# Adding the rotary products of the query tiles in SBUF instead of in the transposes of TensorE

## The chip, the cores and the metric

The kernel runs on the 8 cores of one Trainium2 chip. Each core computes two of the sixteen sequences by itself; nothing is exchanged between cores. The metric is device microseconds of the slowest core. TensorE (PE in the profile) multiplies matrices and transposes, VectorE (DVE), ScalarE (ACT) and GpSimd (POOL) work on elements, SyncE (SP) issues the loads. SBUF is the working memory; TensorE writes only to the eight banks of PSUM, which GpSimd does not read here. Each engine runs its own list of instructions in order, and semaphores hold it where it needs another's result.

## What is computed

A block of grouped-query attention with rotary positions, a feed-forward layer, an RWKV block on the first step of its recurrence, and the feed-forward layer again, each on a layer-normed input and added to it. What matters here is the attention, cut:

```python
qkv = einsum('bsh,oh->bso', x, w_qkv)              # 16 query heads, 4 key heads, 4 value heads of 128
q, k = layernorm(q, qn_g, qn_b), layernorm(k, kn_g, kn_b)
q = q * cos + rotate_half(q) * sin                 # rotate_half([a, b]) = [-b, a]
k = k * cos + rotate_half(k) * sin
scores = einsum('bhqd,bhkd->bhqk', q, k) / sqrt(128)
weights = softmax(where(causal, -inf, scores))
x = x + einsum('bsd,od->bso', einsum('bhqk,bhkd->bhqd', weights, v), w_o)
```

## The kernel before

**Tiles.** Attention runs over eight tiles t, each one key-value head (with its four query heads) of one sequence. A tile has three parts u: u = 0 and u = 1 are the first and second 128 query rows of four heads (128x512), u = 2 is keys and values (two 128x128 blocks of each). A stage is named with both, so turnq.3.1 is stage turnq of tile 3, part 1.

**From projection to scores.** `project` (TensorE) puts a part into one of two PSUM banks; `square` (ScalarE) sums its squares; `power` (GpSimd) makes ve and then rstd of them; `normalise` (ScalarE) writes qn. The next project into that bank waits for this. Layer norm's gain and bias and the rotary factors are folded into three tables: tabA (cosine), tabB (sine) and tabC (the bias after rotation). `first` (line 399) writes m1 = qn * tabA, `second` (line 407) writes m2 = qn * tabB with its halves exchanged; VectorE or GpSimd does either. `turnq` (`turn_qk`, line 560) then transposes tabC, m1 and m2 of each head onto the same PSUM bank, so that the sum of the three is formed there: 3 x 4 transposes for a query part, 3 x 2 for the key part. `qhi` (ScalarE) and `qlo` (VectorE) split the result into a rounded and a remaining part, since each product of two fp32 matrices is made of three matmuls (`products`, line 195).

**From scores on.** `scores` (TensorE), `maxima` (VectorE), `exps` (ScalarE, with the row sums), `rinv` and `norm` (VectorE), `turnp` (transposes of the probabilities on TensorE), `phi`/`plo` (the split), `sums` (times v), `ohi`/`olo`, `out` (times w_o) and `add`. At the end of attention the feed-forward layer begins: `fxhat`, `fturn`, `fxhi`, then per eighth `up` (TensorE), `silu` (ScalarE), `gate` (VectorE), `hhi`/`hlo`, `down` (TensorE). `wghi`/`wglo`, `wohi`/`wolo`, `fwhi`/`fwlo` and `rwhi`/`rwlo` split the weights of projection, output, feed-forward and RWKV. `warm` is a run of matmuls on zeros that only occupies TensorE.

**What sets the order.** Four tables, TENSOR_ORDER, SCALAR_ORDER, GPSIMD_ORDER and VECTOR_ORDER (lines 95 to 181), list the stages of each engine; an engine's program is its table. A stage named in both of the last two tables' set SHARED goes to the engine in whose table it stands. SyncE issues the loads in the order of its code; those of the RWKV weights (rw_raw, line 512) wait until all turnq are done, as their memory is that of attention tiles.

**RWKV.** Per sequence s: `ryhat`, `rturn`, `diff`, `mix`, `proj`, then the gates `gr`, `ge`, the stage `o` with its rounded part (`ohat`) and its rest (`orest`), `rout`, and `ry` (y, needed by `yadd`). They hang on each other, mostly through VectorE.

Of the kernel before, what the change touches and what calls it, by code (L numbers as in the profile page):

```python
# [89 lines left out]
def stages_of(text):  # L90
# [5 lines left out]
    warm.11 turnx.0 warm.11 project.0.0 warm.2 project.0.1 warm.2 warm.9 turnx.1 project.0.2 warm.5 project.1.0  # L96
    turnq.0.0 turnq.0.1 project.1.1 turnq.0.2 warm.2 project.1.2 warm.7 scores.0.0 scores.0.1 project.2.0
    project.2.1 turnp.0.0 scores.0.2 turnq.1.0 turnq.1.1 project.2.2 turnq.1.2 sums.0.0 project.3.0 scores.1.0
    scores.1.1 turnp.0.1 turnp.0.2 project.3.1 turnq.2.0 scores.1.2 turnq.2.1 turnq.2.2 project.3.2 sums.0.1
    project.4.0 turnp.1.0 turnp.1.1 scores.2.0 scores.2.1 turnp.1.2 out.0 project.4.1 turnq.3.0 scores.2.2  # L100
    turnq.3.1 sums.1.0 project.4.2 turnq.3.2 sums.1.1 scores.3.0 project.5.0 scores.3.1 turnp.2.0 turnp.2.1
    turnp.2.2 out.1 scores.3.2 turnq.4.0 turnq.4.1 project.5.1 turnq.4.2 project.5.2 sums.2.0 sums.2.1 turnp.3.0
    scores.4.0 turnp.3.1 project.6.0 turnp.3.2 scores.4.1 project.6.1 turnq.5.0 scores.4.2 out.2 sums.3.0
    turnq.5.1 project.6.2 turnq.5.2 turnp.4.0 sums.3.1 project.7.0 scores.5.0 turnp.4.1 scores.5.1 turnp.4.2
    out.3 project.7.1 sums.4.0 scores.5.2 sums.4.1 turnq.6.0 project.7.2 turnq.6.1 turnq.6.2 turnp.5.0 out.4
    turnp.5.1 turnp.5.2 scores.6.0 sums.5.0 scores.6.1 sums.5.1 scores.6.2 turnq.7.0 turnq.7.1 turnq.7.2 out.5
    turnp.6.0 turnp.6.1 turnp.6.2 scores.7.0 scores.7.1 fturn.0 sums.6.0 sums.6.1 up.0.0 up.0.1 scores.7.2
    turnp.7.0 out.6 up.0.2 turnp.7.1 turnp.7.2 sums.7.0 down.0.0 up.0.3 sums.7.1 down.0.1 up.0.4 out.7 up.0.5
    down.0.2 down.0.3 up.0.6 down.0.4 fturn.1 up.0.7 down.0.5 up.1.0 down.0.6 up.1.1 down.0.7 up.1.2 down.1.0
    up.1.3 down.1.1 rturn.0.0 up.1.4 down.1.2 up.1.5 down.1.3 up.1.6 down.1.4 up.1.7 down.1.5 proj.0.0 down.1.6  # L110
# [6 lines left out]
""")
SCALAR_ORDER = stages_of("""
    wgsum.0.1 wghi.0.0 wghi.0.1 xhi.0 wghi.1.0 square.0.0 wohi.0 square.0.1 normalise.0.0 wghi.1.1 xhi.1
    normalise.0.1 square.0.2 wohi.1 wghi.2.0 vhi.0 square.1.0 normalise.0.2 fwhi.0 qhi.0.0 normalise.1.0 fwhi.1  # L120
    qhi.0.1 qhi.0.2 square.1.1 square.1.2 fwhi.2 vhi.1 normalise.1.1 normalise.1.2 exps.0.0 square.2.0 fwhi.3
    phi.0.0 square.2.1 normalise.2.0 exps.0.1 qhi.1.0 qhi.1.1 normalise.2.1 exps.0.2 qhi.1.2 wghi.2.1 square.2.2
    ohi.0.0 vhi.2 square.3.0 normalise.2.2 phi.0.1 phi.0.2 exps.1.0 square.3.1 normalise.3.0 qhi.2.0 exps.1.1
    qhi.2.1 qhi.2.2 normalise.3.1 exps.1.2 ohi.0.1 square.3.2 square.4.0 phi.1.0 phi.1.1 vhi.3 phi.1.2
    normalise.3.2 fwhi.4 wghi.3.0 normalise.4.0 exps.2.0 square.4.1 qhi.3.0 exps.2.1 qhi.3.1 wghi.3.1 ohi.1.0
    square.4.2 qhi.3.2 normalise.4.1 ohi.1.1 exps.2.2 vhi.4 phi.2.0 exps.3.0 phi.2.1 phi.2.2 square.5.0
    normalise.4.2 qhi.4.0 qhi.4.1 normalise.5.0 square.5.1 qhi.4.2 exps.3.1 exps.3.2 ohi.2.0 normalise.5.1
    phi.3.0 square.5.2 ohi.2.1 vhi.5 normalise.5.2 square.6.0 wohi.2 exps.4.0 normalise.6.0 phi.3.1 phi.3.2
    square.6.1 qhi.5.0 ohi.3.0 exps.4.1 qhi.5.1 normalise.6.1 qhi.5.2 exps.4.2 ohi.3.1 square.6.2 vhi.6 phi.4.0
    phi.4.1 normalise.6.2 phi.4.2 square.7.0 exps.5.0 exps.5.1 square.7.1 ohi.4.0 normalise.7.0 exps.5.2 ohi.4.1  # L130
    qhi.6.0 square.7.2 normalise.7.1 qhi.6.1 vhi.7 qhi.6.2 wohi.3 normalise.7.2 phi.5.0 phi.5.1 phi.5.2 exps.6.0
    fwhi.5 ohi.5.0 exps.6.1 ohi.5.1 qhi.7.0 exps.6.2 qhi.7.1 qhi.7.2 phi.6.0 rwhi.0 phi.6.1 phi.6.2 rwhi.1
    fxhi.0 ohi.6.0 exps.7.0 silu.0.0 ohi.6.1 silu.0.1 rwhi.2 exps.7.1 exps.7.2 phi.7.0 hhi.0.0 phi.7.1 silu.0.2
    hhi.0.1 phi.7.2 rwhi.3 ohi.7.0 silu.0.3 hhi.0.2 ohi.7.1 silu.0.4 rwhi.4 hhi.0.3 hhi.0.4 silu.0.5 hhi.0.5
    rwhi.5 silu.0.6 fxhi.1 hhi.0.6 rwhi.6 silu.0.7 silu.1.0 hhi.0.7 hhi.1.0 silu.1.1 hhi.1.1 silu.1.2 silu.1.3
    hhi.1.2 hhi.1.3 silu.1.4 rshift.0.0 hhi.1.4 silu.1.5 silu.1.6 hhi.1.5 mixhi.0.0 mixhi.0.1 mixhi.0.2 hhi.1.6
    silu.1.7 hhi.1.7 wexp.0 rtanh.0 rshift.1.0 ohat.0 mixhi.1.0 mixhi.1.1 mixhi.1.2 rshift.0.1 wexp.1 mixhi.0.3
    rtanh.1 ksilu.0.0 ohat.1 mixhi.0.4 ksilu.0.1 ksilu.0.2 khi.0.0 khi.0.1 khi.0.2 ctanh.0 ksilu.0.3 khi.0.3
    rshift.1.1 mixhi.1.3 ksilu.1.0 mixhi.1.4 ksilu.1.1 khi.1.0 ksilu.1.2 khi.1.1 fxhi.2 khi.1.2 ksilu.1.3
    silu.2.0 silu.2.1 khi.1.3 hhi.2.0 ctanh.1 silu.2.2 hhi.2.1 silu.2.3 hhi.2.2 silu.2.4 hhi.2.3 hhi.2.4  # L140
    silu.2.5 hhi.2.5 silu.2.6 fxhi.3 silu.2.7 hhi.2.6 silu.3.0 hhi.2.7 hhi.3.0 silu.3.1 silu.3.2 hhi.3.1
    silu.3.3 hhi.3.2 hhi.3.3 silu.3.4 silu.3.5 hhi.3.4 silu.3.6 hhi.3.5 silu.3.7 hhi.3.6 hhi.3.7
""")
GPSIMD_ORDER = stages_of("""
    lnroot.0 wglo.0.1 lnroot.1 power.0.0 power.0.1 first.0.0 power.0.2 second.0.1 power.1.0 second.0.2 power.1.1
    power.1.2 second.1.0 power.2.0 power.2.1 fwlo.3 first.2.1 power.2.2 power.3.0 power.3.1 first.3.1 power.3.2
    second.3.1 power.4.0 power.4.1 first.4.1 power.4.2 power.5.0 power.5.1 second.5.1 power.5.2 power.6.0
    power.6.1 power.6.2 power.7.0 power.7.1 second.7.0 power.7.2 second.7.1 fwlo.5 froot.0 froot.1 hlo.0.4
    hlo.1.0 rwlo.2 rroot.0.0 rroot.0.1 rroot.1.0 rroot.1.1 mixlo.1.0 yroot.0 mixlo.1.2 mixlo.0.4 klo.0.0 yroot.1
    froot.2 klo.1.2 froot.3 hlo.3.3 hlo.3.4 hlo.3.5  # L150
""")
VECTOR_ORDER = stages_of("""
# [1092 lines left out]
```

## Time and profile before

| | us |
|---|---|
| median of 3 runs (284.62 to 285.45) | 284.85 |
| the profiled execution's own time | 284.59 |
| its span, first to last instruction, slowest core (core 4) | 282.8 |
| spans of the other cores | 281.4 to 282.7 |
| busy in it: TensorE, weight loads, VectorE, ScalarE, GpSimd | 267.8, 242.1, 212.6, 183.6, 81.0 |

The times of the profile count from the first instruction of core 4. In its tables a line such as L575 is a line of the kernel, "bank<-ident,m" is output<-inputs with the numbers of buffers left out (so m is m1 or m2), and the busy time of a matmul reaches to its modelled end, so that matmuls in a row overlap. PEclk is the granted clock of TensorE, 1.00 being its higher level.

### The profile page before, as it was taken

The page shows a single profiled execution, that of the slowest core. Times are in us where ns is not written, and L with a number is a line of the kernel's source. Part 1 is how long each engine was busy: PE and PEld are TensorE (multiplying, and loading weights), DVE is VectorE, ACT ScalarE, POOL GpSimd, SP SyncE. Part 2 cuts the span into 40 slices and gives each one's busy share as a digit, 9 for nine tenths or more (in the row PEclk, how much of TensorE's full clock was granted, in tenths as well). Part 3 has the DMA queues.
Part 4 walks back from the last instruction along what each step waited for, and adds up shares of the span by engine and source line. Part 5 has one row for each costly group of instructions (what it writes and reads, how often), then busy time and mean ns, then how long its engine had stood idle before and what let it go on. Part 6 is the DMA issues. An engine that isn't in the chain of part 4 may idle for free.

```text
span 282.8 us, 5627 instructions; the slowest of 8 cores (281.4 to 282.8 us)
## 1 busy us (share of the span) xinstructions
PE 267.8 (95%) x1998; PEld 242.1 (86%) x2001; DVE 212.6 (75%) x443; ACT 183.6 (65%) x595; POOL 81.0 (29%) x94
## 2 busy tenths in 40 slices
...
GB/s 142 314 320 307 66 63 2 1 2 0 3 1 74 3 0 3 38 38 0 0 218 269 0 2 2 0 2 0 0 0 3 1 2 0 2 0 2 37 2 37
DMA packets 5291, 13.87 MB, mean 49 GB/s; under 512 B 656, under 2 KB 1936, under 8 KB 5264
## 3 DMA queue, kind: packets, MB, share of 16 engines
...
q8 instruction: 16, 0.26, 0.4%
...
## 4 chain that ended last, share of the span: by engine, by line
PE 67%; ACT 10%; DVE 8%; DMA 5%; POOL 5%; issue 3%; SPq 1%; POOLq 0%; ACTq 0%; DVEq 0%
PE bank L199 56%; PE bank L575 6%; PE bank L602 3%; DMA rw_raw<-w_rwkv 3%; DMA wg_raw<-w_group 2%; POOL rstd L926 2%; ACT sq L787 2%; ACT qn L808 2%; ACT probs L833 2%; POOL ve L924 1%; PE bank L588 1%; PE bank L540 1%; ACT L847 1%; DVE qT_lo L1004 1%; ACT qn L754 1%
## 5 line engine op out<-in xcount | busy, mean ns | idle before, releaser
L199 PE MATMUL bank<-xT_hi,fw_hi 128*128 128x256 f32 x128 | 36.3, 283 | 0.2 <-DVE xT_lo L1073 0.2
L199 PE MATMUL bank<-xT_lo,fw_hi 128*128 128x256 f32 x128 | 35.9, 280 | 0.0
L199 PE MATMUL bank<-xT_hi,fw_lo 128*128 128x256 f32 x128 | 35.8, 280 | 0.0
L833 ACT ACTIVATE probs<-bank,negmax 128x128 f32<-128x128 f32 (+1 forms) x64 | 27.0, 459 | 2.3 <-DVE negmax L1032 2.0
L847 ACT ACTIVATE f_h<-bank 128x256 f32<-128x256 f32 x32 | 12.3, 384 | 23.5 <-PE bank L199 21.2
L808 ACT ACTIVATE qn<-bank,rstd 128x128 f32<-128x128 f32 x80 | 24.2, 419 | 2.4 <-POOL rstd L926 1.1
L926 POOL TENSOR_TENSOR rstd<-ve,half 128x4 f32<-128x4 f32 (+1 forms) x24 | 24.5, 1019 | 1.9
L924 POOL TENSOR_TENSOR ve<-ssum,deps 128x4 f32<-128x4 f32 (+1 forms) x24 | 11.6, 483 | 46.0 <-ACT sq L787 46.0
L199 PEld LDWEIGHTS bank<-xT_hi,fw_hi 128*128 128x128 f32 x128 | 24.1, 188 | 0.6 <-DVE xT_lo L1073 0.6
L1079 DVE TENSOR_TENSOR f_h<-f_h,bank 128x256 f32<-128x256 f32 x32 | 13.3, 417 | 14.9 <-ACT f_h L847 14.8
L199 PEld LDWEIGHTS bank<-xT_hi,fw_lo 128*128 128x128 f32 x128 | 24.1, 189 | 0.0
L199 PEld LDWEIGHTS bank<-xT_lo,fw_hi 128*128 128x128 f32 x128 | 24.1, 188 | 0.0
L199 PE MATMUL bank<-wg_hi,xT_hi 128*128 128x512 f32 (+1 forms) x64 | 23.2, 362 | 0.8 <-POOL wg_lo L423 0.5
L852 ACT CAST f_h_hi<-f_h 128x256 fp32r<-128x256 f32 x32 | 13.0, 406 | 16.4 <-PE bank L199 12.5
L787 ACT ACTIVATE sq<-bank 128x128 bf16<-128x128 f32 x80 | 22.1, 326 | 1.2 <-PE bank L199 1.2
L575 PE MATMUL bank<-ident,m 128*128 128x128 f32 x160 | 21.6, 273 | 0.7 <-POOL m L417 0.7
L199 PE MATMUL bank<-wg_hi,xT_lo 128*128 128x512 f32 (+1 forms) x64 | 21.6, 338 | 0.0
L199 PE MATMUL bank<-wg_lo,xT_hi 128*128 128x512 f32 (+1 forms) x64 | 21.5, 336 | 0.0
L776 ACT CAST pT_hi<-bank 128x512 fp32r<-128x512 f32 x24 | 14.0, 612 | 10.9 <-PE bank L602 10.7
L739 PE MATMUL bank<-idle 128*128 128x512 bf16 x62 | 19.2, 458 | 1.5 <-POOL deps L943 1.3
L199 PE MATMUL bank<-qT_hi 128*128 128x128 f32 (+1 forms) x64 | 20.2, 316 | 0.0
L787 ACT ACTIVATION_READ_ACCUMULATOR sq<-bank 128x1 f32 x80 | 19.4, 257 | 0.0
...
## 6 DMA issues: line engine op xcount, KB each, us to landing
...
```

Source lines behind the costliest of these rows:

```text
L199: mm = pe.matmul(out, lhs[a], rhs[b], start=first and n == 0, stop=last and n == 2, skip_group_check=True)
L575: return pe.matmul(o, src, ident[:, :], start=clear, stop=False, is_transpose=True, skip_group_check=True)
L739: pe.matmul(G[0][:, :] if tail else W[:, :], idle[:, 0:P], idle[:, :], start=True, stop=True, skip_group_check=True)
L776: act.copy(dst, turn_bank(use)[:, 0:width]).then_inc(turned_hi[use[0]], 1)
L787: a = act.activation(sq[:, u, h * D:(h + 1) * D], bank[:, at:at + D], ACT.Square, accum_out=ssum[:, u, h:h + 1])
L808: a = act.activation(qn[:, u, h * D:(h + 1) * D], bank[:, at:at + D], ACT.Copy, scale=rstd[:, u, h:h + 1])
L833: a = act.activation(probs[:, u, h * keys:(h + 1) * keys], bank[:, h * keys:(h + 1) * keys], ACT.Exp, bias=negmax[:, r:r + 1], accum_out=r ...
L847: act.activation(f_h[:, t % 2, :], G[t % 2][:, 0:SEQ], ACT.Silu).then_inc(silu, 1)
L852: act.copy(f_hs[0][:, d % 2, :], f_h[:, d % 2, :]).then_inc(h_hi, 1)
L924: pool.tensor_tensor(ve[:, u, 0:n], ssum[:, u, 0:n], deps[:, 0:n], ALU.add).then_inc(var_ready, 1)
L926: pool.tensor_tensor(rstd[:, u, 0:n], ve[:, u, 0:n], half[:, 0:n], ALU.pow).then_inc(rstd_ready, 1)
L1079: dve.tensor_tensor(h, h, G[t % 2][:, SEQ:2 * SEQ], ALU.mult).then_inc(h_made, 1)
```

## The change

Two new stages can stand in the tables of VectorE and GpSimd: `rotate` writes m1 = m1 + m2 in SBUF, and `biased` adds tabC to m2. The tables of this kernel hold `rotate` for all sixteen query parts (14 on VectorE, 2.1 and 7.0 on GpSimd), for no key part, and `biased` for none. For a part with `rotate`, turnq transposes tabC and m1 alone, and the transposes of tabC no longer wait for `first`. `second` of the next tile waits for the part's `rotate` and no longer for its turnq, as m2 is read by nothing else.

```diff
 SHARED = (..., "tables", "first",
-          "second")
+          "second", "biased", "rotate")
...
+BIASED, ROTATED = ({stage[1:] for stage in VECTOR_ORDER + GPSIMD_ORDER if stage[0] == kind} for kind in ("biased", "rotate"))
...
-        def rope_ready(eng, t, u):
+        def rope_ready(eng, t, u, sums=False):
             eng.wait_ge(qn_ready, U * t + u + 1)
-            after(eng, turned["turnq"], U * (t - 1) + u + 1)
             if t == 0:
                 eng.wait_ge(*split("tables", u // 2))
+            elif sums and (t - 1, u) in ROTATED:
+                eng.wait_ge(*split("rotate", t - 1, u))
+            else:
+                eng.wait_ge(turned["turnq"], U * (t - 1) + u + 1)
...
         def second(eng, t, u):
-            rope_ready(eng, t, u)
+            rope_ready(eng, t, u, True)
...
+        def rotate(eng, t, u):
+            eng.wait_ge(*split("first", t, u))
+            eng.wait_ge(*split("biased" if (t, u) in BIASED else "second", t, u))
+            n = QC if u < 2 else NB * D
+            eng.tensor_tensor(m1[:, u, 0:n], m1[:, u, 0:n], m2[:, u, 0:n], ALU.add).then_inc(split("rotate", t, u)[0], 1)
...
                 def turn_qk(t, u):
-                    pe.wait_ge(*split("first", t, u))
                     bank = take_turn_bank(("turnq", t, u))
                     heads = range(REP if u < 2 else NB)
-                    for h in heads:
-                        turn_onto(bank[:, h * P:(h + 1) * P], tabC[:, 0, u, :] if u < 2 else tabC[:, 1, h, :], h == 0)
-                    for h in heads:
-                        turn_onto(bank[:, h * P:(h + 1) * P], m1[:, u, h * D:(h + 1) * D], False)
-                    pe.wait_ge(*split("second", t, u))
-                    for h in heads:
-                        mm = turn_onto(bank[:, h * P:(h + 1) * P], m2[:, u, h * D:(h + 1) * D], False)
+                    sources = [(m1, u, "rotate" if (t, u) in ROTATED else "first")]
+                    if (t, u) not in ROTATED:
+                        sources.append((m2, u, "biased" if (t, u) in BIASED else "second"))
+                    clear = True
+                    if (t, u) not in BIASED:
+                        if t == 0:
+                            pe.wait_ge(*split("tables", u // 2))
+                        for h in heads:
+                            mm = turn_onto(bank[:, h * P:(h + 1) * P], tabC[:, 0, u, :] if u < 2 else tabC[:, 1, h, :], h == 0)
+                        clear = False
+                    for m, row, kind in sources:
+                        pe.wait_ge(*split(kind, t, u))
+                        for h in heads:
+                            mm = turn_onto(bank[:, h * P:(h + 1) * P], m[:, row, h * D:(h + 1) * D], clear and h == 0)
+                        clear = False
                     mm.then_inc(turned["turnq"], 1)
```

All four order tables are written anew. TensorE's and ScalarE's hold the same stages in another order. Between VectorE and GpSimd shared stages change sides: to GpSimd go first 1.2, 2.0, 3.0, 4.0, 4.2, 5.2, 6.0 and 6.2, second 0.0, 2.0, 2.1, 2.2, 3.0, 3.2, 4.1, 6.0 and 7.2, wolo.2, wolo.3 and fwlo.1; to VectorE go first 0.0 and 4.1, second 0.1, 0.2, 5.1 and 7.1, and fwlo.3; after attention some low parts of the feed-forward and RWKV layers (hlo, klo, mixlo, rwlo) change sides too. One line of a table, as an example:

```diff
 GPSIMD_ORDER = stages_of("""
...
-    power.1.2 second.1.0 power.2.0 power.2.1 fwlo.3 first.2.1 power.2.2 power.3.0 power.3.1 first.3.1 power.3.2
...
+    second.1.0 first.1.2 power.2.0 power.2.1 second.2.0 first.2.1 first.2.0 power.2.2 second.2.1 second.2.2
```

On TensorE, turnq.2.0 and the start of scores.1.2 before (tabC, m1 and m2 are sources of transposes, x4 is their number):

```order
L575 MATMUL bank2<-ident,tabC 128x128 x4
L575 MATMUL bank2<-ident,m1 128x128 x4
L575 MATMUL bank2<-ident,m2 128x128 x4
L588 MATMUL bank6<-low 128x2x128
L199 MATMUL bank6<-qT_hi 128x256
L199 MATMUL bank6<-qT_lo,qT_hi 128x256
L199 MATMUL bank6<-qT_hi,qT_lo 128x256
```

The same place in the changed kernel, where line 606 is the transpose of turnq:

```order
L606 MATMUL bank2<-ident,tabC 128x128 x4
L606 MATMUL bank2<-ident,m1 128x128 x4
L619 MATMUL bank6<-low 128x2x128
L203 MATMUL bank6<-qT_hi 128x256
L203 MATMUL bank6<-qT_lo,qT_hi 128x256
L203 MATMUL bank6<-qT_hi,qT_lo 128x256
```

The four transposes of m2 are gone; the other query parts change in the same way.

On GpSimd, tiles 2 and 3 before, from power.2.1 on (ve and rstd are one power, fw_lo is fwlo.3, m1 is first.2.1):

```order
L924 TENSOR_TENSOR ve<-ssum,deps 128x4
L926 TENSOR_TENSOR rstd<-ve,half 128x4
L433 TENSOR_TENSOR fw_lo<-fw_raw,fw_hi 128x1024
L403 TENSOR_TENSOR m1<-qn,tabA 128x512
L924 TENSOR_TENSOR ve<-ssum,deps 128x2
L926 TENSOR_TENSOR rstd<-ve,half 128x2
L924 TENSOR_TENSOR ve<-ssum,deps 128x4
L926 TENSOR_TENSOR rstd<-ve,half 128x4
L924 TENSOR_TENSOR ve<-ssum,deps 128x4
L926 TENSOR_TENSOR rstd<-ve,half 128x4
```

The same place in the changed kernel, from power.2.1 on (m2 from tabB is second, m1 from tabA is first, m1 from m1 and m2 is rotate.2.1):

```order
L955 TENSOR_TENSOR ve<-ssum,deps 128x4
L957 TENSOR_TENSOR rstd<-ve,half 128x4
L426 TENSOR_TENSOR m2<-qn,tabB 128x4x2x64
L412 TENSOR_TENSOR m1<-qn,tabA 128x512 x2
L955 TENSOR_TENSOR ve<-ssum,deps 128x2
L957 TENSOR_TENSOR rstd<-ve,half 128x2
L426 TENSOR_TENSOR m2<-qn,tabB 128x4x2x64
L426 TENSOR_TENSOR m2<-qn,tabB 128x2x2x64
L955 TENSOR_TENSOR ve<-ssum,deps 128x4
L957 TENSOR_TENSOR rstd<-ve,half 128x4
L441 TENSOR_TENSOR m1<-m1,m2 128x512
```

The weight split fwlo.3 has left this place; second.2.0 and first.2.0 now stand ahead of power.2.2, two second and then the add rotate.2.1 on either side of power.3.0.

On ScalarE, the end of attention before, from rwhi.1 on (probs is exps, f_h from a bank is silu, oT_hi is ohi, xT0_hi is fxhi.0, ACT_TABLE_LOAD loads the table of a function):

```order
L771 CAST rw_hi<-rw_raw 128x1024
L841 CAST xT0_hi<-bank1 128x512
L776 CAST oT_hi<-bank4 128x512
L833 ACTIVATE probs,rowsum<-bank6,negmax 128x128 x4
L847 ACT_TABLE_LOAD
L847 ACTIVATE f_h<-bank0 128x256
L776 CAST oT_hi<-bank2 128x512
L847 ACTIVATE f_h<-bank1 128x256
L771 CAST rw_hi<-rw_raw 128x1024
L833 ACT_TABLE_LOAD
L833 ACTIVATE probs,rowsum<-bank5,negmax 128x256 x2
L833 ACTIVATE probs,rowsum<-bank6,negmax 128x256 x2
```

The same place in the changed kernel, from ohi.6.0 on:

```order
L807 CAST oT_hi<-bank4 128x512
L864 ACTIVATE probs,rowsum<-bank6,negmax 128x128 x4
L807 CAST oT_hi<-bank2 128x512
L878 ACT_TABLE_LOAD
L878 ACTIVATE f_h<-bank0 128x256
L864 ACT_TABLE_LOAD
L864 ACTIVATE probs,rowsum<-bank5,negmax 128x256 x2
L878 ACT_TABLE_LOAD
L878 ACTIVATE f_h<-bank1 128x256
L883 CAST f_h_hi<-f_h 128x256
L864 ACT_TABLE_LOAD
L864 ACTIVATE probs,rowsum<-bank6,negmax 128x256 x2
```

silu.0.0 and silu.0.1 now stand between the parts of exps.7, with a table load at each change of function; rwhi.1 and rwhi.2 stand behind exps.7.2.

On TensorE the same place changes from "turnp.7.0 out.6 up.0.2 turnp.7.1 turnp.7.2 sums.7.0 down.0.0 up.0.3 sums.7.1 down.0.1" to "up.0.2 turnp.7.0 out.6 turnp.7.1 turnp.7.2 sums.7.0 down.0.0 down.0.1 up.0.3 sums.7.1". On VectorE, ry.1 moves from between o.0 and diff.1.0 to behind o.1.

## Rows read from the trace of the kernel before

**Rows 1.** Table of stages, core 4; each engine's busy us (instructions).

```profile
core 4: us, PE busy (x) PEld busy (x) DVE busy (x) ACT busy (x) POOL busy (x), PEclk, DMA share, GB/s
20.00:47.00 27.00, 25.98 (x178) 22.14 (x177) 23.91 (x41) 26.27 (x102) 19.61 (x19) 1.00 0.39 131
47.00:60.00 13.00, 12.83 (x94) 11.63 (x94) 12.54 (x23) 12.37 (x56) 6.60 (x8) 1.00 0.00 1
60.00:125.00 65.00, 64.98 (x485) 59.84 (x484) 55.42 (x95) 52.92 (x218) 20.53 (x28) 1.00 0.06 18
...
140.00:165.00 25.00, 23.42 (x176) 21.14 (x175) 18.15 (x38) 18.86 (x42) 0.69 (x1) 1.00 0.48 138
165.00:198.00 33.00, 33.00 (x279) 32.91 (x278) 27.05 (x68) 16.35 (x37) 6.02 (x6) 1.00 0.00 1
```

**Rows 2.** Chain that ended last: start us, us, what.

```profile
47.35 0.39 PE bank L588
...
68.56 1.31 PE bank L575 x12
...
123.67 1.44 PE bank L199 x12
...
136.87 3.29 PE bank L575 x30
...
154.61 1.28 ACT L833
...
158.08 1.24 DVE probs L1045
...
203.98 0.64 DVE y L989 x2
```

**Rows 3.** TensorE's waits, 47 to 140 us: us in total, times, longest.

```profile
PE bank L602 <- DVE qT_lo L1004: 0.2, 1, 0.2
```

**Rows 4.** Groups by form: out<-in xcount | busy us, mean ns | idle before.

```profile
L575 PE MATMUL bank<-ident,m 128*128 128x128 f32 x160 | 21.6, 273 | 0.7 <-POOL m L417 0.7
...
L417 POOL TENSOR_TENSOR m<-qn,tabB 128x512 f32<-128x512 f32 x6 | 8.2, 1373 | 4.2 <-ACT qn L808 2.3 <-PE bank L575 1.8
...
L417 DVE TENSOR_TENSOR m<-qn,tabB 128x512 f32<-128x512 f32 x10 | 6.8, 681 | 0.0
...
L771 ACT CAST rw_hi<-rw_raw 128x1024 fp32r<-128x1024 f32 x6 | 6.3, 1049 | 1.7 <-DMA rw_raw<-w_rwkv 1.7
...
L428 DVE TENSOR_TENSOR wo_lo<-wo_raw,wo_hi 128x1024 fp32r<-128x1024 f32 x4 | 5.3, 1322 | 0.2 <-ACT wo_hi L763 0.2
...
L433 POOL TENSOR_TENSOR fw_lo<-fw_raw,fw_hi 128x1024 fp32r<-128x1024 f32 x2 | 4.8, 2384 | 7.1 <-ACT fw_hi L767 7.1
...
L417 DVE TENSOR_TENSOR m<-qn,tabB 128x256 f32<-128x256 f32 x7 | 2.9, 413 | 0.8 <-ACT qn L808 0.8
...
L417 POOL TENSOR_TENSOR m<-qn,tabB 128x256 f32<-128x256 f32 x1 | 1.4, 1352 | 0.0
```

**Rows 5.** Timeline, GpSimd and VectorE: start us, us, engine, operation.

```profile
44.02 2.39 POOL L433 TENSOR_TENSOR fw_lo<-fw_raw,fw_hi 128x1024 fp32r<-128x1024 f32 x1
...
45.68 1.27 DVE L403 TENSOR_TENSOR m<-qn,tabA 128x512 f32<-128x512 f32 x1
...
116.98 1.21 DVE L433 TENSOR_TENSOR fw_lo<-fw_raw,fw_hi 128x1024 fp32r<-128x1024 f32 x1
...
117.05 1.21 POOL L924 TENSOR_TENSOR ve<-ssum,deps 128x4 f32<-128x4 f32 x1 [3.69 <-ACT sq L787]
...
118.33 1.01 POOL L926 TENSOR_TENSOR rstd<-ve,half 128x4 f32<-128x4 f32 x1
...
119.05 0.68 DVE L417 TENSOR_TENSOR m<-qn,tabB 128x512 f32<-128x512 f32 x1
```

**Rows 6.** GpSimd's ve: ns min/median/max, first and last start.

```profile
L924 POOL TENSOR_TENSOR ve<-ssum,deps x24: 189/201/1207, 17.5 to 125.8; 128x4 f32<-128x4 f32 x16, 128x2 f32<-128x2 f32 x8
```

**Rows 7.** Timeline of ScalarE, the table load.

```profile
154.61 1.28 ACT L833 ACT_TABLE_LOAD   x1
```

More of the change, by code:

```diff
@@ L95 @@
 TENSOR_ORDER = stages_of("""
[L96 to L110, printed above, removed]
```

155 lines of the change are left out of this document (90 added, 65 removed).

## The prediction

> **What bounds the kernel now.** I read the stage table first. From 47 to 125 us TensorE is busy for 77.8 of 78 us at granted clock 1.00 (2.4 GHz), with VectorE and ScalarE close behind: 12.54 and 12.37 of 13 us from 47 to 60, 55.4 and 52.9 of 65 us after that [rows 1]. A high TensorE share alone proves nothing, as ends of matmuls are modelled, so I looked at the chain that ended last and at TensorE's waits. From scores.1.0 at 47.35 us the chain is TensorE piece after piece, turnq.3.0 at 68.56 and a run of projections at 123.67 among them [rows 2]; and from 47 to 140 us TensorE waits for another engine once, for 0.2 us [rows 3]. That stretch is bound by TensorE's own instructions. Ahead of it, from 20 to 47 us, ScalarE is busy for 26.27 of 27 us [rows 1] and the chain changes engine every microsecond: there TensorE is only one of several. From 140 to 165 us TensorE is short of work by 25 - 23.4 = 1.6 us [rows 1], and the chain passes ScalarE's table load at 154.61 and VectorE's probs at 158.08 [rows 2]. Later, in the RWKV stage, the chain leaves TensorE for a serial piece of VectorE, the two y at 203.98 among it [rows 2].
>
> **What is removed.** Each query tile's turnq loses its four transposes of m2: 12 become 8, and the key tile keeps 6. Over 16 query tiles 64 transposes go. The grouped row gives each 273 ns [rows 4], but that is its latency; the chain gives what the stream pays: 1.31 us for the 12 of turnq.3.0, or 0.109 us each [rows 2]. So 64 x 0.109 = 7.0 us leave TensorE's program, not 17.5.
>
> Tiles 2 to 7 run inside the bound stretch: 48 x 0.109 = 5.2 us. I count all of it, as a gain of 5.2, and charge new waits apart, below. Tiles 0 and 1 run ahead of 47 us: 16 x 0.109 = 1.7 us, of which between nothing and all reaches the end. ScalarE has 0.7 us of idle time in that stretch [rows 1] and its work is the same; VectorE gets four adds more there. ScalarE's order helps a little, since exps.0.2 now stands behind qhi.1.2, on which scores.1.0 waits. I take 0.4.
>
> **What is added.** Sixteen adds of m1 and m2, 128x512: 14 on VectorE, 2 on GpSimd. The trace has no such add; the nearest row is VectorE's product with tabB of the same shape and the same two SBUF operands, 0.68 us [rows 4], so 14 x 0.68 = 9.5 us for VectorE. In exchange five 512-wide and six 256-wide products (net) go to GpSimd, 5 x 0.68 + 6 x 0.41 = 5.9 us, and two wo_lo, 2 x 1.32 = 2.6 us [rows 4]. VectorE's load therefore grows by 1.0 us only. GpSimd's grows: seven more 512-wide operations at 1.37, six 256-wide ones between half of that and the one row of 1.35 (I take 0.8), two of 128x1024 at 2.38 [rows 4]: 9.6 + 4.8 + 4.8 = 19 us, on top of 27.1 us busy between 47 and 125 and 19.6 between 20 and 47 [rows 1].
>
> The add is a new step between the products and turnq: 0.68 us of latency per query tile. What hides it: the four bias transposes no longer wait for `first` and run meanwhile (0.44 us), and TensorE's order has other stages between. Behind the wait on VectorE's queue stand the qlo, plo and maxima that TensorE needs next. On GpSimd, `power` now stands behind products: power.2.2 behind second.2.0, first.2.1 and first.2.0. ScalarE's normalise waits for it, then the bank of project.3.1. In return `second` of the next tile waits only for the add, no longer for turnq.
>
> The price of these new waits on TensorE lies between nothing (it waits 0.2 us in 93 now [rows 3]) and all of the 5.2. The nearest row is the one attention stretch in which TensorE does wait, 140 to 165 us, with 1.6 us [rows 1]. I take a loss of 1.6.
>
> The trace has a row that speaks against moving work to GpSimd. At 45.68 us VectorE's product takes 1.27 us in place of 0.68 while GpSimd's fw_lo runs from 44.02 to 46.41; at 117.05 GpSimd's ve takes 1.21 us beside VectorE's fw_lo [rows 5], against a median of 0.20 [rows 6]. But the product at 119.05 beside rstd keeps its 0.68 [rows 5].
> The Trainium skill, page "SBUF — State Buffer", section "Who interferes with whom", says why: an instruction of VectorE with two SBUF inputs and one of GpSimd that reads SBUF cannot run together, and the later one is held until the other ends. By that rule the first two rows agree, and the third fits only if rstd reads little; read strictly it makes the second rival below.
>
> **The order around the end of attention.** ScalarE's table load takes 1.28 us [rows 7]. Before, it is paid three times there, since silu.0.0 and silu.0.1 stand together. Now silu.0.0 stands between exps.7.0 and exps.7.1, and silu.0.1 ahead of exps.7.2: two loads more, 2 x 1.28 = 2.6 us, ahead of the last softmax. In exchange rwhi.1 and rwhi.2, 2 x 1.05 = 2.1 us [rows 4], now stand behind it. So exps.7.2 comes about 0.5 us later, counted from the last turnq; and up.0.2 no longer stands between out.6 and turnp.7.1, so TensorE will idle some 2 us ahead of turnp.7.1. That is not all lost: up.0.0 can start about one rw_hi earlier, 1.05 us, as xT_hi no longer queues behind rwhi.1, and down.0.1 now fills the place ahead of sums.7.1, whose pT_lo TensorE awaits now. Bounds: a gain of 1.6 (all that TensorE is short of there) and a loss of 2.6 (both loads unhidden). I take 0. The rw_raw loads still wait for the last turnq, so they move with it.
>
> In the RWKV stage ry.1 moves on VectorE from between o.0 and diff.1.0 to behind o.1: its 0.64 us leave the chain [rows 2]. Bounds 0 and 0.64; I take a gain of 0.6, since TensorE has nothing else there. The rest after 165 us (which engine does which low part, places of up and down) is covered by a TensorE busy for 33 of 33 us from 165 to 198 [rows 1]; I take nothing for it.
>
> **Sum.** Against the profiled execution's own 284.59 us (span 282.8 us and 1.8 us around it), which is 0.26 us below the median of 284.85: -5.2 - 0.4 + 1.6 + 0 - 0.6 = -4.6 us, so 280.0 us.
>
> **The rivals.**
> *The table loads are paid in full.* If the last softmax really ends the wait, and nothing of the moved work fills the gap, 2.6 us are added: 282.6 us. For it: the chain passes through that load and probs [rows 2]. Against it: the two rw_hi that leave. Chance 0.12.
> *VectorE and GpSimd hold each other up.* 13 more wide operations on GpSimd (24 for 11); if each costs VectorE what the one at 45.68 cost, 0.6 us, that is 7.8 us on an engine that is 68.0 us busy in the 78 from 47 to 125 [rows 1], which the change wants to make 74. VectorE would want 75.8 us with no gap at all, and some waits: 3 us are given back, 283.0 us. For it: [rows 5]. Against it: VectorE's ten 512-wide tabB products average 0.681 us [rows 4], so none of them was held for long. Chance 0.12.
> *Slower: GpSimd's queue becomes the bound.* GpSimd takes its queue in order, and one 512-wide product takes 1.37 us [rows 4]. If one such product stands, unhidden, ahead of each tile's last rstd, TensorE's project of the next tile waits 1.4 us per tile. The change loses from the point at which a tile's new waits pass 8 x 0.109 = 0.87 us. Six tiles at 1.4 us are 8.4: -5.2 - 0.4 - 0.6 + 8.4 = +2.2, 286.8 us. For it: for tile 2 GpSimd has four 512-wide products, one 256-wide, an add and three pairs of ve and rstd almost back to back. Against it: between 60 and 125 us it is busy for only 20.5 of 65 us [rows 1]. Chance 0.11.
>
> **How the numbers follow.** My forecast, 277 to 282 us with 280.0 its middle, has 0.62; better than 277, which would take the 1.6 of waits, all of tiles 0 and 1 and the gap at 140 to 165, has 0.03; the rivals have 0.12, 0.12 and 0.11. A measurement of this kernel can tell about 0.3%, 0.85 us, from no change, so faster means below 284.0. Faster: 0.62 + 0.03 + 0.12 + most of the second rival, 0.07 = 0.84; within 0.3%: the rest of that one, 0.05; slower: 0.11. The range runs from 277.0 to 284.0; above it lies 0.16, below it 0.03.
>
> **What would show it.** Right: turnq's group with m (m1 and m2) falls from 160 to 96 transposes, tabC stays at 80; TensorE's waits between 47 us and the last turnq stay below 2 us; the last turnq ends near 136 us instead of 140.2 (136.87 + 3.29 [rows 2]); ScalarE has 8 table loads for 6; TensorE waits some 2 us for probs at turnp.7.1. The forecast is wrong if the chain ahead of the last turnq passes through POOL rstd or the adds again and again, if VectorE's products and adds average well over 0.68 us, or if the stretch from the last turnq to the first down grows by more than 2 us.

## The result and the profile after

The changed kernel takes 281.78 us in the median against 284.85 us before, a ratio of 0.9882 with a 95% interval of 0.9856 to 0.9907: faster by about 3.1 us. Medians here and below are of all executions, a few of which ran in the chip's slower state, while ratios and intervals leave those out (the other three of the changed kernel have a median of 281.64 us). The forecast was 280.0 us, with a range of 277.0 to 284.0. The slowest core's span fell from 282.8 to 279.9 us, on core 4 both times.

The table of stages of the changed kernel, core 4 (engine busy us, granted clock), answers to [rows 1]:

```profile
core 4: us, PE busy (x) PEld busy (x) DVE busy (x) ACT busy (x) POOL busy (x), PEclk, DMA share, GB/s
20.00:47.00 27.00, 25.94 (x167) 20.75 (x166) 25.30 (x43) 26.56 (x106) 20.76 (x21) 1.00 0.41 138
47.00:60.00 13.00, 11.87 (x87) 10.37 (x86) 11.99 (x19) 11.58 (x53) 12.47 (x14) 1.00 0.00 1
60.00:121.00 61.00, 61.00 (x447) 55.88 (x447) 55.88 (x96) 52.11 (x211) 30.97 (x33) 1.00 0.06 19
...
136.00:161.00 25.00, 22.39 (x165) 21.07 (x164) 17.29 (x37) 20.76 (x43) 4.05 (x3) 0.93 0.42 138
161.00:194.00 33.00, 33.00 (x275) 32.71 (x274) 25.05 (x64) 17.55 (x39) 7.95 (x8) 1.00 0.00 1
```

TensorE is still the bound from 60 us to the last turnq at 135.5 us. Two stretches stand out: 47 to 60 us, where GpSimd is now busy for 12.47 of 13 us and TensorE for 11.87 only, and 136 to 161 us, where TensorE is short of 2.6 us and its mean granted clock is 0.93. TensorE's waits of the changed kernel between 47 and 165 us name both places (us in total, times, longest); [rows 3] and the last steps of [rows 2] are their counterparts:

```profile
PE bank L633 <- DVE probs L1076: 2.6, 1, 2.6
PE bank L606 <- DVE pT_lo L1035: 0.9, 1, 0.9
PE bank L606 <- POOL m L441: 0.2, 1, 0.2
```

Groups of the changed kernel by form (L606 is turnq's transpose, L441 the add, L426 and L412 the products with tabB and tabA, L878 silu, L864 exps), beside [rows 4]:

```profile
L606 PE MATMUL bank<-ident,m 128*128 128x128 f32 x96 | 14.5, 274 | 0.2 <-POOL m L441 0.2
...
L606 PE MATMUL bank<-ident,tabC 128*128 128x128 f32 x80 | 12.8, 274 | 0.9 <-DVE pT_lo L1035 0.9
L441 DVE TENSOR_TENSOR m<-m 128x512 f32<-128x512 f32 x14 | 9.9, 711 | 0.2
...
L878 ACT ACT_TABLE_LOAD x3 | 3.8, 1283 | 0.1
L441 POOL TENSOR_TENSOR m<-m 128x512 f32<-128x512 f32 x2 | 2.6, 1286 | 0.0
L864 ACT ACT_TABLE_LOAD x2 | 2.6, 1283 | 0.0
```

The transposes of m1 and m2 fell from 160 to 96, those of tabC stayed at 80. VectorE pays 0.711 us for an add instead of the 0.68 taken. With three loads elsewhere there are eight table loads instead of six.

The span of core 4 divides as follows. The last turnq ends at 135.46 us instead of 140.16 [rows 2]: -4.7. From there to the first transpose of fturn.1 it takes 36.86 us instead of 35.20: +1.7. From fturn.1 to the end it takes 107.6 instead of 107.4: +0.1. The sum is -2.9. The loss between the last turnq and fturn.1 is this piece of the chain of the changed kernel (start us, us, what):

```profile
143.81 0.98 ACT probs L864 x5
...
145.82 1.28 ACT L878
...
147.52 1.28 ACT L864
...
149.85 1.28 ACT L878
...
151.84 1.28 ACT L864
...
154.40 1.24 DVE probs L1076
...
155.68 1.97 PE bank L633 x8
```

Four table loads stand on the path to turnp.7.1, where before there were two (at 151.22 and, in [rows 2], at 154.61 us). And the eight transposes of turnp.7.1 and turnp.7.2 take 1.97 us on the chain, though a transpose costs 0.109 us. The stage table by smaller windows says why: after the wait the granted clock of core 4 is at its lower level (1.2 GHz); core 0 waits as long at the same place and keeps its clock (first row core 4, second row core 0):

```profile
155.70:159.10 3.40, 3.40 (x13) 3.11 (x14) 3.01 (x5) 2.81 (x5) 0.00 (x0) 0.51 0.00 0
```

```profile
157.00:160.40 3.40, 3.40 (x27) 3.27 (x28) 3.01 (x5) 2.80 (x5) 0.00 (x0) 1.00 0.00 0
```

Five cores (1 to 5) fell there, three (0, 6, 7) did not. From the last turnq to fturn.1 the five take 36.6 to 36.9 us, the three 35.3. So the fall costs about 1.5 us.

### The profile page after: what moved, and what is told of

Same layout as the page of the kernel before. It is cut to its first block, busy times and chain, and to the rows that moved or that the text cites. A ratio compares the mean times of both kernels' runs of the same rounds, so it can differ in the third digit from the quotient of the medians.

```text
span 279.9 us, 5515 instructions; the slowest of 8 cores (277.4 to 279.9 us)
## 1 busy us (share of the span) xinstructions
PE 261.8 (94%) x1937; PEld 236.8 (85%) x1937; DVE 215.2 (77%) x447; ACT 187.1 (67%) x597; POOL 98.2 (35%) x106
## 4 chain that ended last, share of the span: by engine, by line
PE 70%; ACT 12%; DVE 7%; POOL 5%; issue 3%; DMA 2%; SPq 0%; ACTq 0%; POOLq 0%; DVEq 0%
PE bank L203 60%; PE bank L606 5%; PE bank L633 4%; ACT sq L818 3%; DMA wg_raw<-w_group 2%; ACT qn L839 2%; ACT probs L864 2%; PE bank L564 1%; DVE wg_raw L995 1%; POOL rstd L957 1%; ACT wg_hi L790 1%; PE bank L619 1%; ACT L864 1%; ACT L878 1%; DVE probs L1076 1%
## 5 line engine op out<-in xcount | busy, mean ns | idle before, releaser
L878 ACT ACTIVATE f_h<-bank 128x256 f32<-128x256 f32 x32 | 12.3, 384 | 29.4 <-PE bank L203 24.2
L957 POOL TENSOR_TENSOR rstd<-ve,half 128x4 f32<-128x4 f32 (+1 forms) x24 | 27.1, 1130 | 1.9
L864 ACT ACTIVATE probs<-bank,negmax 128x128 f32<-128x128 f32 (+1 forms) x64 | 26.9, 456 | 0.6 <-DVE negmax L1063 0.4
L955 POOL TENSOR_TENSOR ve<-ssum,deps 128x4 f32<-128x4 f32 (+1 forms) x24 | 8.7, 362 | 36.9 <-ACT sq L818 36.9
L203 PE MATMUL bank<-fw_hi,f_h_hi 128*128 128x256 f32 x64 | 18.4, 287 | 0.3 <-DVE f_h_lo L484 0.3
L203 PE MATMUL bank<-wo_hi,oT_hi 128*128 128x256 f32 x64 | 18.4, 287 | 0.0
```

The costliest lines, as they stand in the source:

```text
L203: mm = pe.matmul(out, lhs[a], rhs[b], start=first and n == 0, stop=last and n == 2, skip_group_check=True)
L864: a = act.activation(probs[:, u, h * keys:(h + 1) * keys], bank[:, h * keys:(h + 1) * keys], ACT.Exp, bias=negmax[:, r:r + 1], accum_out=r ...
L878: act.activation(f_h[:, t % 2, :], G[t % 2][:, 0:SEQ], ACT.Silu).then_inc(silu, 1)
L955: pool.tensor_tensor(ve[:, u, 0:n], ssum[:, u, 0:n], deps[:, 0:n], ALU.add).then_inc(var_ready, 1)
L957: pool.tensor_tensor(rstd[:, u, 0:n], ve[:, u, 0:n], half[:, 0:n], ALU.pow).then_inc(rstd_ready, 1)
```

## The experiments

Times are medians; each ratio is to the kernel before, measured on the same chip, with its 95% interval. "Last turnq" is its end, median of the eight cores: 140.2 us before, 135.3 after. From the start of scores.1.0 to there TensorE does the same work in all these kernels, but for the transposes taken away: that takes 92.8 us on every core before, and in the changed kernel 87.0 us on cores 1, 3 and 5 and 88.7 on the other five.

**The end of attention: e1_silu_pair and e4_before_interleaved.** One takes the two loads out of the changed kernel, the other puts them into the kernel before.

```diff
 e1, ScalarE:
-ohi.6.1 silu.0.0 exps.7.1 silu.0.1 hhi.0.0 exps.7.2 phi.7.0 rwhi.1
+ohi.6.1 silu.0.0 silu.0.1 exps.7.1 exps.7.2 hhi.0.0 phi.7.0 rwhi.1
 e1, VectorE:
-hlo.0.0 gate.0.1 rinv.7.1 norm.7.1 plo.7.0
+gate.0.1 rinv.7.1 norm.7.1 hlo.0.0 plo.7.0
 e4, ScalarE (kernel before):
-silu.0.0 ohi.6.1 silu.0.1 rwhi.2 exps.7.1 exps.7.2
+silu.0.0 ohi.6.1 rwhi.2 exps.7.1 silu.0.1 exps.7.2
```

> The changed kernel with one edit at the end of attention: silu.0.0 and silu.0.1 stand together ahead of exps.7.1 (hhi.0.0 and hlo.0.0 move behind the last softmax), so that two of its eight table loads go (8 -> 6). Theory (the two loads of 1.28 us make TensorE wait 2.76 us ahead of turnp.7.1, and the granted clock falls behind that wait): the wait falls below 0.5 us, no stretch at half clock near 155 us, the last turnq to fturn.1 shrinks from 37.0 to 33-34.5 us, and the time is 277.5 to 279.3 us. Rival (TensorE is short of work there anyway: the rounding of weights or the split of the probabilities ends the wait next): 281.0 to 281.8 us.

Measured: 278.75 us, ratio 0.9773 (0.9754 to 0.9792). TensorE's table of stages, core 4 of e1, from the last turnq to fturn.1:

```profile
135.40:150.00 14.60, 14.60 (x117) 13.75 (x116) 11.42 (x27) 11.91 (x29) 3.40 (x2) 1.00 0.76 235
150.00:158.00 8.00, 8.00 (x64) 7.55 (x63) 6.16 (x11) 6.66 (x16) 0.17 (x1) 1.00 0.01 2
158.00:168.30 10.30, 10.30 (x85) 10.10 (x84) 7.99 (x20) 6.59 (x13) 1.27 (x2) 1.00 0.01 2
```

No gap, no fall on any core, and 32.8 us from the last turnq to fturn.1 on all eight. Against the three cores of the changed kernel that kept their clock (35.3) this is 2.5 us: the two loads, 2 x 1.28, were paid in full, or nearly, as the edit also moves hhi.0.0 (0.30 us on the chain) behind the last softmax. Against the kernel before (34.2 to 35.2 us) it is 1.4 to 2.4 us better, with the same work on TensorE: the rest of the new order there is a gain, which the loads hid.

> The kernel before with one edit: silu.0.1 moves from ahead of exps.7.1 to between exps.7.1 and exps.7.2, which costs two more table loads (6 -> 8); nothing else is touched, the transposes stay at 12. Theory (the loads are paid): TensorE's wait ahead of turnp.7.1 grows from 0.26 to about 2.8 us, the granted clock falls behind it, 287.2 to 289.2 us. Rival (loads hidden beside TensorE's own work): 284.5 to 285.3 us.

Measured: 288.78 us, ratio 1.0124 (1.0103 to 1.0144), 3.8 us slower than before. Its wait ahead of turnp.7.1 (slowest core):

```profile
PE bank L602 <- DVE probs L1045: 3.1, 1, 3.1
```

The interval to fturn.1 grows from 34.2 to 35.2 us to 37.4 to 38.9. The clock fell on seven cores and not on core 6. From the start of turnp.7.1 to fturn.1 core 6 takes 16.0 us, as all cores of the kernel before do, and the seven take 16.5 to 16.7; in the changed kernel the same stretch takes 15.1 us without the fall and 16.4 to 16.7 with it. So here the fall costs 0.4 to 0.6 us instead of 1.5: core 6 waits 0.7 us for a pT_lo in this stretch, core 0 does not. The same interleaving costs 3.8 us in this kernel and 3.0 in the changed one.

**The clock alone: e5_idle.**

```diff
                 def turn_probs(t, u):
-                    pe.wait_ge(p_ready, NB * t + min(u, 1) + 1)
                     bank = take_turn_bank(("turnp", t, u))
+                    if (t, u) == (NT - 1, 1):
+                        for _ in range(11):
+                            pe.matmul(bank[:, :], idle[:, 0:P], idle[:, :], start=True, stop=True, skip_group_check=True)
+                    pe.wait_ge(p_ready, NB * t + min(u, 1) + 1)
```

> The changed kernel with eleven matmuls on zeros (128x512) ahead of TensorE's wait at turnp.7.1, on the bank that turnp.7.1 then overwrites; the orders stay. It leaves the wait and takes the fall of the granted clock away. Theory (the fall has a price of its own; in the changed kernel the stretch from turnp.7.1 to the first rturn wait takes 50.0 us on core 4, which falls, and 48.5 us on cores 0 and 6, which don't): no core at half clock between 150 and 165 us, that stretch 48.5 us on all eight cores, and 0 to 1.6 us off the time, 280.2 to 281.8 us, as the slowest core then may be one that didn't fall. Rival (the clock doesn't matter there, the stretch waits for ScalarE and VectorE): the stretch stays near 50 us on most cores, 281.3 to 282.3 us.

Measured: 280.95 us, ratio 0.9858 (0.9831 to 0.9884). No core fell, and all eight take 35.3 us from the last turnq to fturn.1, what the three unfallen cores of the changed kernel take; the wait is still there, 0.2 us of it visible behind the idle matmuls. So the fall cost 1.5 us on each core that had it, apart from the wait. The runs e2 and e7 below, which keep the wait, show it too: it fell on four and on two cores, and from turnp.7.1 to fturn.1 these take 1.4 to 1.6 us longer than the others. In the time of the slowest core this shows less: the interval overlaps with that of the changed kernel.

**Orders and adds apart: e2_orders_only, e3_adds_only, e10_narrow_adds, e9_old_pe_act.**

```diff
 e2, VectorE and GpSimd (all sixteen):
-... first.0.0 rotate.0.0 wglo.2.0 vlo.0 rotate.0.1 wglo.1.0 ...
+... first.0.0 wglo.2.0 vlo.0 wglo.1.0 ...
 e3, VectorE of the kernel before (all sixteen on VectorE):
-... second.2.1 maxima.1.0 ... second.3.0 maxima.2.1 second.3.2 ...
+... second.2.1 rotate.2.1 maxima.1.0 ... second.3.0 rotate.3.0 maxima.2.1 second.3.2 rotate.3.1 ...
 e10, on top of e3:
-            n = QC if u < 2 else NB * D
+            n = 16
```

> The changed kernel without its sixteen adds: turnq transposes tabC, m1 and m2 again (160 transposes of m), all four orders stay as in the changed kernel. Theory (TensorE pays 0.109 us for each of 64 transposes, and the adds cost some 0.9 us of new waits): last turnq 4.5 to 6.5 us later than in the changed kernel, 286.3 to 288.5 us, slower than the kernel before, since the interleaved table loads stay. Rival (the new orders make the gain, and the adds cost what they save): 281 to 282.5 us.

Measured: 287.89 us, ratio 1.0077 (1.0051 to 1.0103). Last turnq at 139.9 us, 4.6 us behind the changed kernel and level with the kernel before. From scores.1.0 to there all cores take 92.0 us, 5.0 more than cores 1, 3 and 5 of the changed kernel, for 48 transposes: 0.104 us each. The gain up to the last turnq is the adds'; the new orders alone give nothing there, and the loads at the end of attention then make the kernel slower than before.

> The orders of the kernel before with the sixteen adds put into VectorE's alone, each behind the later of its two products; nothing else is moved. Theory (the transposes are what counts, but VectorE gets 10.9 us more without giving products to GpSimd, and is 12.5 of 13 us busy between 47 and 60 us): last turnq 3 to 4.5 us earlier than before, the end of attention as before, 280.3 to 282.3 us. Rival 1 (VectorE becomes the bound, the new division between VectorE and GpSimd is needed): within 1 us of the kernel before, 284 to 286 us. Rival 2 (the new division costs more than it gives): below 280 us.

Measured: 292.46 us, ratio 1.0261 (1.0244 to 1.0279): 7.5 us slower than before, outside every expectation. Last turnq at 147.3 us. The timelines of GpSimd and VectorE (e3, core 4) and the row of TensorE that follows show the largest wait, which all eight cores have:

```profile
43.88 2.88 POOL L455 TENSOR_TENSOR fw_lo<-fw_raw,fw_hi 128x1024 fp32r<-128x1024 f32 x1
```

```profile
44.44 2.87 DVE L424 TENSOR_TENSOR m<-qn,tabB 128x512 f32<-128x512 f32 x1
```

```profile
48.77 0.77 PE L201 MATMUL bank<-pT_hi,v_hi 128*128 128x512 f32 x1 [2.79 <-DVE qT_lo L1033]
```

VectorE's product of 0.68 us starts 0.56 us behind GpSimd's weight split and ends 0.55 us behind its end. It was held for its whole length; the qlo behind it is 2.2 us late, TensorE waits 2.8 us, and the clock falls (mean 0.87 from 47 to 60 us). In the kernel before this product ran from 42.49 us, ahead of the split, and the next one met only the last 0.7 us of it [rows 5]. The four adds ahead of it had moved it to 44.44, just behind the start of the split. The Trainium skill, page "SBUF — State Buffer", section "Who interferes with whom", has it so: the one that comes first keeps the shared ports for its whole instruction, and the other waits. By that rule the product should end one product's length, 0.68 us, behind the split; here it is 0.55. What else TensorE loses ahead of the last turnq lies in smaller waits, among them 1.7 us for adds and 1.3 us for a `first`.

> e3_adds_only with its sixteen adds cut from 128x512 to 128x16 (the rest of each sum is left out); places and waits stay. It asks whether the 7.5 us that e3_adds_only lost come from VectorE's load or from where the adds stand. Theory A (load: sixteen adds of 0.69 us on an engine that was 12.5 of 13 us busy): VectorE gets about 0.1 us for each add, the time falls to 279.5 to 283 us, under the kernel before. Theory B (places: VectorE and TensorE wait for the add's two inputs, whatever its width): 288 us or more.

Measured: 287.57 us, ratio 1.0086 (1.0055 to 1.0116); last turnq at 142.1 us; an add takes 0.29 us. Neither theory alone: 4.9 of the 7.5 us came with the width of the adds (VectorE's load, and what it is held beside), and 2.7 us stay with adds of 0.29 us at the same places. TensorE was 7.0 us of transposes lighter all the while, so what is left of the adds, and where they stand, still cost more than the transposes gave.

For the fourth run, only part of the tables is old:

```diff
 e9, TensorE up to scores.7.1 and ScalarE up to exps.7.0:
-... scores.1.2 turnq.2.1 project.3.2 turnq.2.2 sums.0.1 scores.2.0 turnp.1.0 ...
+... scores.1.2 turnq.2.1 turnq.2.2 project.3.2 sums.0.1 project.4.0 turnp.1.0 ...
```

> e1_silu_pair (VectorE's and GpSimd's orders of the changed kernel, silu.0.0 and silu.0.1 together) with the orders of the kernel before on TensorE up to scores.7.1 and on ScalarE up to exps.7.0, but for 24 entries of ScalarE around tile 7. It asks why the adds alone made the kernel slower by 7.5 us. Theory A (VectorE was overloaded: it is the products given to GpSimd that pay for the adds; TensorE's and ScalarE's orders hardly matter): 278 to 281 us. Theory B (the add is a new step, and the old orders of TensorE and ScalarE ask for its result too early): 283 to 291 us, with waits of TensorE for the adds.

Measured: 322.98 us, ratio 1.13 (1.125 to 1.1349). Theory B's side, though far beyond its number: TensorE waits mostly for VectorE's probs, pT_lo and qT_lo, less for the adds themselves. Two sets of orders that fit different partners do not mix; the run says nothing finer than that. The order tables written anew are no side matter of this change, all the same: up to the last turnq neither the orders alone (e2) nor the adds alone (e3) gain anything.

**GpSimd's share: e8_narrow and e12_best.**

```diff
 e8, first and second (rotate likewise):
-            n = REP if u < 2 else NB
+            n = 1 if eng is nc.gpsimd and t else REP if u < 2 else NB
 e12, VectorE of e1:
-norm.1.0 wgcen.3.0 plo.0.2 qlo.2.0 maxima.1.2
+norm.1.0 plo.0.2 qlo.2.0 maxima.1.2 wgcen.3.0
```

> The changed kernel with GpSimd's products and adds of tiles 1 to 7 cut from 128x512 or 128x256 to 128x128 (three quarters or half of these values are left out); places and waits stay. Theory (GpSimd's work costs TensorE only the waits of tile 2, 0.9 to 2.4 us, and nothing from 60 us to the last turnq): the last turnq 0.5 to 2.4 us earlier, 279.3 to 281.3 us. Rival (VectorE and GpSimd hold each other up everywhere, or GpSimd's queue is the bound): VectorE's adds and products fall to 0.68 us each and the last turnq comes 3 us or more earlier, under 279 us.

Measured: 280.67 us, ratio 0.9852 (0.9823 to 0.988); last turnq at 133.4 us, 1.9 us earlier. VectorE's adds fall from 0.711 to 0.685 us, and TensorE's waits of 0.9 and 0.2 us in tile 2 are gone. From scores.1.0 to the last turnq all eight cores now take 87.0 to 87.1 us, what three of them took in the changed kernel. With most of GpSimd's width removed no more than that comes back: in the changed kernel the hold-up is a matter of tile 2, on five cores. This is it, from the timelines of GpSimd, VectorE and TensorE (changed kernel, core 4):

```profile
54.09 1.69 POOL L412 TENSOR_TENSOR m<-qn,tabA 128x512 f32<-128x512 f32 x1
55.75 1.85 POOL L426 TENSOR_TENSOR m<-qn,tabB 128x512 f32<-128x512 f32 x1
```

```profile
54.56 1.91 DVE L995 SCALAR_TENSOR_TENSOR wg_raw<-csum,wg_raw 128x640 f32<-128x640 f32 x1
56.39 0.68 DVE L1035 TENSOR_TENSOR pT_lo<-bank,pT_hi 128x512 fp32r<-128x512 f32 x1
```

```profile
57.12 0.44 PE L606 MATMUL bank<-ident,tabC 128*128 128x128 f32 x2 [0.90 <-DVE pT_lo L1035]
```

wgcen.3.0 (mean of its eight in the kernel before 0.82 us) is held until the first product ends and then holds the second one. The pT_lo behind it, which reads a PSUM bank and only one operand in SBUF, runs its 0.68 us beside GpSimd. On cores 1, 3 and 5 of the same execution wgcen.3.0 comes first by 0.05 to 0.07 us. It keeps its 0.82 us, and GpSimd's product is the one that is held (VectorE and GpSimd, core 3):

```profile
53.06 0.82 DVE L995 SCALAR_TENSOR_TENSOR wg_raw<-csum,wg_raw 128x640 f32<-128x640 f32 x1
```

```profile
53.13 1.91 POOL L412 TENSOR_TENSOR m<-qn,tabA 128x512 f32<-128x512 f32 x1 [0.67 <-ACT qn L839]
```

TensorE does not wait there on these cores. So the hold-up of tile 2, with a late rotate.2.1 on GpSimd ahead of it, costs the other five 1.7 us (88.7 for 87.0), of which the rows of waits show 1.1.

> e1_silu_pair with wgcen.3.0 moved on VectorE from ahead of plo.0.2 to behind maxima.1.2. In the changed kernel that wgcen takes 1.91 us at 54.56 us, beside two products of GpSimd, and TensorE waits 0.90 us at 57.12 for the plo behind it. Theory (the hold-up reached the path only because plo stood behind it): no wait of 0.9 us near 57 us on any core, 277.3 to 278.3 us. Rival (the next step of tile 2 is as late, the wait only changes its name): 278.5 to 279.2 us.

Measured: 277.92 us, ratio 0.9765 (0.9739 to 0.9791). The 0.9 us wait is gone on all cores (it stood on five of eight in the changed kernel), and the last turnq moves from 135.3 to 134.9 us. But from scores.1.0 to there five cores take 88.3 us and three 87.4 to 87.5: most of the hold-up is still there under other names (on core 0 waits of 0.4 us for a qT_lo and 0.2 for rotate.2.1), as the rival had it. Against e1 the intervals overlap, so that the gain in time is not shown. It is the lowest median of the study.

**Taking more off TensorE: e13_biased and e14_three_biased.** The stage `biased` of the change adds tabC in SBUF, so that turnq transposes m1 alone.

```diff
 e13, GpSimd of e12 (e14: 5.0, 6.0 and 6.1 only):
-power.3.2 first.3.1 second.3.1 power.4.0 ... power.4.2 power.5.0 second.4.1 first.4.2 power.5.1
+power.3.2 biased.3.0 first.3.1 second.3.1 biased.3.1 power.4.0 ... power.4.2 biased.4.0 power.5.0 second.4.1 biased.4.1 first.4.2 power.5.1 biased.5.0
-power.6.0 power.6.1 second.6.0 first.6.0 power.6.2 power.7.0
+power.6.0 biased.5.1 power.6.1 second.6.0 first.6.0 biased.6.0 power.6.2 biased.6.1 power.7.0
```

> e12_best with eight biased stages on GpSimd (tiles 3 to 6, both query parts: tabC is added to m2 there, 1.29 us each, in GpSimd's idle time between 60 and 121 us; four adds move back on VectorE), so that 32 more transposes leave TensorE, 32 x 0.109 = 3.5 us. Theory A (TensorE is still the bound from 60 us to the last turnq): 2 to 3.5 us off, 274 to 276 us. Theory B (VectorE, 55.9 of 61 us busy, or the hold-up by GpSimd is the bound next): within 1 us of e12_best, 277 to 279.5 us.

Measured: 279.72 us, ratio 0.9825 (0.9804 to 0.9847). From the groups of e13, and its stage table from 60 us:

```profile
L434 POOL TENSOR_TENSOR m<-m,tabC 128x512 f32<-128x512 f32 x8 | 11.2, 1404 | 3.3 <-DVE m L426 3.1
L441 DVE TENSOR_TENSOR m<-m 128x512 f32<-128x512 f32 x14 | 10.9, 788 | 1.0 <-POOL m L434 0.7
```

```profile
60.00:121.00 61.00, 57.02 (x402) 50.46 (x401) 55.37 (x89) 50.18 (x205) 41.36 (x41) 1.00 0.06 18
```

3.5 us of transposes left, and TensorE is idle for 4 us where it had been busy without a gap. Slower than e12 by 1.8 us, on the side of theory B and beyond it.

> e12_best with three biased stages on GpSimd instead of the eight of e13_biased: 5.0, 6.0 and 6.1, whose adds stand 7 to 14 us ahead of their turnq in the changed kernel; rotate.5.0 moves behind norm.3.1 and rotate.6.0 behind add.2 on VectorE. 12 transposes less on TensorE, 12 x 0.109 = 1.3 us. Theory (e13_biased lost by the waits of the parts whose sum is asked for soon, 3.0 to 4.1 and 5.1; with slack the transposes come off in full): 276.4 to 277.2 us. Rival (VectorE is the bound from 60 us on, whatever leaves TensorE): 277.6 to 279 us.

Measured: 278.23 us, ratio 0.9781 (0.9766 to 0.9797): the rival's time; that VectorE alone is the bound is not shown. The last turnq ends at 134.85 us, as in e12 (134.86), with 1.3 us less to do; TensorE gets a new wait of 0.6 us for an oT_lo, and an add takes 0.76 us. So from 60 us on TensorE can have had no more than a little lead over the others: in these orders, what the change itself took out of it was about all there was to take in this way.

**RWKV: e7_ry.**

```diff
 VectorE:
-fadd.1 rstat.1 gr.0 ryhat.1 ge.0 o.0 diff.1.0 ... ge.1 o.1 ry.1 mix.0.4
+fadd.1 rstat.1 gr.0 ryhat.1 ge.0 o.0 ry.1 diff.1.0 ... ge.1 o.1 mix.0.4
 GpSimd:
-rroot.1.0 mixlo.1.0 yroot.0 mixlo.1.2 rroot.1.1
+rroot.1.0 rroot.1.1 mixlo.1.0 yroot.0 mixlo.1.2
```

> The changed kernel with ry.1 back between o.0 and diff.1.0 on VectorE (rroot.1.1 moves next to rroot.1.0 on GpSimd, as before). Theory (diff.1.0 waits for hT, which arrives later than ry.1's 0.64 us end, so that moving ry.1 gained nothing): rout.0 starts as long after the last proj.0 as in the changed kernel, 281.4 to 282.2 us. Rival (the 0.64 us were on the chain, and something else ate them): 282.2 to 282.8 us.

Measured: 282.1 us, ratio 0.9904 (0.9873 to 0.9934), which overlaps with the changed kernel's. VectorE's rows at diff.1.0 (yh<-hT), changed kernel first, then e7:

```profile
201.58 0.69 DVE L489 TENSOR_TENSOR yh<-hT 128x512 f32<-128x512 f32 x1 [0.54 <-ACT hT L892]
```

```profile
201.03 0.73 DVE L1019 TENSOR_SCALAR y<-x,r_mv,r_rstd 128x256 f32<-128x256 f32 x2
201.67 0.68 DVE L488 TENSOR_TENSOR yh<-hT 128x512 f32<-128x512 f32 x1
```

Without ry.1, VectorE waits 0.54 us for hT; with it, it works for 0.64 and waits for nothing. From the first yhat to diff.1.0 it takes 2.60 us in the changed kernel (from 198.98) and 2.62 in e7 (from 199.05).

## Why the prediction was right, and where it was not

The sign and the range held, and the time missed the forecast by 1.8 us: the first term held, the second by its size only, and two were wrong.

- **Transposes, -5.2, and tiles 0 and 1, -0.4.** Held. On core 4 scores.1.0 starts 0.6 us earlier (46.75 for 47.35; 46.0 to 48.0 on the eight cores), and the last turnq moves by 4.7 us. The price from the chain was the right one: e2 has 5.0 us for the 48 transposes of tiles 2 to 7. The new orders took another 0.8 us off the same stretch (92.8 to 92.0), for which the sum had no term.
- **New waits, +1.6.** Measured 1.7 on core 4, and nothing on cores 1, 3 and 5. The size was right, the place was not: the lost time sits in tile 2, on five cores, and is not spread over the tiles. The mechanism was that of the second rival (VectorE and GpSimd hold each other up), with a price of 1.7 instead of 3 us; e8 gets nothing more back from 60 us on, where GpSimd is busy for half the time only.
- **End of attention, +0 with bounds of -1.6 and +2.6.** This is the step that failed: measured +1.7 on core 4, the sum of three. The two loads cost 2.5 (e1), as the first rival had priced them. The fall of the clock cost 1.5 (e5); it had no term. The rest of the new order gave back 2.4 (35.20 - 32.78), more than the 1.6 of the lower bound: 1.7 ahead of turnp.7.1, 0.8 behind it. Which of its moves did it, no run takes apart; ScalarE's waits for rw_raw fell from 1.7 us [rows 4] to 0.5. The prediction named the 2 us of idle TensorE there and then let other work cover it; ScalarE, on which the four loads stood in one row, had nothing to cover them with. Its own sign of being wrong showed: from the last turnq to the first down it takes 23.3 us on core 4 instead of 20.9, 2.4 us more where it had named 2. That the time stayed in the range is in part luck: without the 2.4 us that came back it would have been about 284.2 us.
- **RWKV, -0.6.** Failed: measured +0.1 from fturn.1 to the end. ry.1 was on the chain in name: behind it the next wait, for hT, was 0.54 us later than ry.1 began, and took its place (e7).
- **GpSimd's queue as the bound (slower).** Did not happen: from 57 us on the chain is TensorE's alone until 143.2. With the adds in the old orders (e3), or with eight more operations on GpSimd (e13), time is lost, but in both TensorE waits mostly for VectorE and not for GpSimd's queue.
